# Graph attention with residual layer norm: transposed inputs, exponential rows of four batches at once, unrolled loops

## The edit

- x is also given transposed, adj only transposed, fc_w transposed by head; small constants come in two more arrays, all laid out on the host. The transposes of x on TensorE, their copy by ScalarE and the transposing transfers of adj go; adj is read through the casting transfer alone, into three buffers instead of two plus two.
- Batch 0 has its own exponential rows. After that the rows of four batches are made together: four products into one PSUM bank (32 partitions each), one maximum, one small product that picks the maxima, one exponential, one clamp, one store, four transposes.
- The sum of x over a batch is taken by ScalarE in a copy of its own; the four means of a group are four small products and one copy.
- All loops are unrolled in Python.
- Projections go half by half (four chunks for heads 0 to 3, then four for heads 4 to 7) through two PSUM banks instead of three, and a head waits only for its half.
- The copy x + 0.5 of ScalarE goes, since a layer norm takes a constant away.

```diff
-        adj_in = [sb(f"adj_in{q}", [P, NC, N], BF16) for q in range(2)]
-        adjT = [sb(f"adjT{q}", [P, NC, N], BF16) for q in range(2)]
+        adj = [sb(f"adj{n}", [P, NC, N], BF16) for n in range(3)]
-        ps_proj = [pb(f"ps_proj{n}", [P, 512]) for n in range(3)]
+        ps_proj = [pb(f"ps_proj{n}", [P, 512]) for n in range(2)]
+        ps_rows = pb("ps_rows", [P, 512])
...
-                    sp.dma_start_transpose(adjT[q][:, :, ic * P:(ic + 1) * P],
-                                           adj_in[q][:, ic, :]).then_inc(s_adjt[q], 16)
...
-            def xt_copy(b):
-                wait(act, s_xt_ps, b, 1, 1)
-                wait(act, s_xmean, b, 1, 0)
-                act.activation(xT[b[0]][:], ps_misc[:], ACT.Copy, accum_out=x_sum[:]).then_inc(s_xt, 1)
...
-            def xt(b):
-                q = b[0]
-                pe.wait_ge(s_x[q], b[1] * 16 + 16)
-                wait(pe, s_mean, b, 1, 0)
-                for c in range(NC):
-                    t = pe.transpose(ps_misc[:, c * P:(c + 1) * P], x_in[q][:, c, :], ident[:])
-                t.then_inc(s_xt_ps, 1)
...
+            def rows_of(group):
+                pe.wait_ge(s_exp, group + 1)
+                pe.wait_ge(s_xT[group % 2], 16 * (group // 2 + 1))
+                for n in range(GROUP):
+                    m = pe.matmul(ps_rows[LANE * n:LANE * (n + 1), :], w_rows[:], xT_sb[group % 2][:, n, :],
+                                  start=True, stop=True)
+                m.then_inc(s_rows_ps, 1)
...
+            def columns(group):
+                pe.wait_ge(s_min, group + 2)
+                pe.wait_ge(s_cols, group + 1)
+                for c in range(NC):
+                    t = pe.transpose(ps_misc[:, P * c:P * (c + 1)], rows[:, c * P:(c + 1) * P], ident)
+                t.then_inc(s_cols_ps, 1)
...
+                    pe.wait_ge(s_proj_a, NC + n - UNITS - 1)
+                pe.matmul(ps_proj[u % 2][:], xT_sb[(b // GROUP) % 2][:, b % GROUP, jc * P:(jc + 1) * P],
+                          V[:, HALF * half:HALF * (half + 1), :], start=True, stop=True).then_inc(s_proj_ps, 1)
...
+            for b in range(BATCHES):
+                group = b // GROUP + 1
+                for h in range(H):
+                    head(b, h)
+                    if b == 0:
+                        if h == 0:
+                            bias(0)
+                        if h == 2:
+                            columns(0)
+                        if h == 4:
+                            mean(0)
+                    if b % GROUP == 1 and group < GROUPS:
+                        if h == 0:
+                            rows_of(group)
+                        if h == 2:
+                            bias(group)
+                        if h == 6:
+                            columns(group)
+                    if b % GROUP == 2 and group < GROUPS and h == 2:
+                        mean(group)
+                    if b < LAST and 3 <= h <= 6:
+                        proj(b + 1, 2 * (h - 3))
+                        proj(b + 1, 2 * (h - 3) + 1)
...
+                    if h + AHEAD < H:
+                        weights(b, h + AHEAD)
...
+                        add_head(b, h - 1)
...
+                        if h == 3:
+                            statistics(b - 1)
...
                         invert_sums(b, h)
```

More of the change, by code:

```diff
@@ L32, with graph_attention_resnorm @@
 from concourse import mybir
-def graph_attention_resnorm(nc, x, adj, fc_w, fc_b, q_w, q_b, k_w, k_b, fp_w, fp_b, out):
+H = 8
+LANE = 32
+K_ROW, B_ROW = H, 2 * H
+SLOPE = 0.01
+LOG_LIFT = 60 * math.log(2.0)
+def graph_attention_resnorm(nc, x, xT, adjT, fcT, fp, small, mats, out):
     F32 = mybir.dt.float32
@@ L58, in graph_attention_resnorm @@
     FIRST = 2
[L59 to L60 removed]
+    MEAN_AFTER = 6
+    assert P == D and B_ROW + H <= LANE and BATCHES % GROUP == 0
     ctx = ExitStack()
@@ L71, in sem @@
             return ctx.enter_context(nc.semaphore(name))
[L74 to L98, removed]
+        fcT_sb = sb("fcT", [P, H, D])
+        fp_sb = sb("fp", [P, H, D])
+        small_sb = sb("small", [P, P + 10])
+        mats_sb = sb("mats", [P, 3, P])
+        fcb_cols = small_sb[:, 0:P]
+        qk_w = small_sb[:, P:P + 2]
+        qk_b = small_sb[:, P + 2:P + 4]
+        row_scale = small_sb[:, P + 4:P + 5]
+        row_shift0 = small_sb[:, P + 5:P + 6]
+        minus_half = small_sb[:, P + 6:P + 10]
+        ident, pick_max, fpb = (mats_sb[:, n, :] for n in range(3))
+        w_rows = sb("w_rows", [P, LANE])
+        c_parts = sb("c_parts", [P, 4])
+        c_sum = sb("c_sum", [P, 1])
+        row_shift = sb("row_shift", [P, 1])
         V = sb("V", [P, H, D])
@@ L127, in graph_attention_resnorm @@
         mean_rstd = sb("mean_rstd", [P, NC])
[L128 to L133, removed]
+        result = [sb(f"result{n}", [P, NC, D]) for n in range(2)]
+        first_dram = nc.dram_tensor("first_dram", [H, N], F32, kind="Internal").ap()
+        rows_dram = nc.dram_tensor("rows_dram", [2, P, N], F32, kind="Internal").ap()
@@ L146, in graph_attention_resnorm @@
[L146 to L157, removed]
+        s_fc = [sem(f"fc_w_loaded{n}") for n in range(2)]
@@ new lines, in graph_attention_resnorm @@
+        s_fp = [sem(f"fp_w_loaded{n}") for n in range(2)]
+        s_small = sem("small_constants_loaded")
+        s_mats = sem("matrices_loaded")
+        s_xT0 = sem("first_xT_loaded")
+        s_xT = [sem(f"xT_group_loaded{n}") for n in range(2)]
+        s_x = [sem(f"x_loaded{n}") for n in range(3)]
+        s_adj = [sem(f"adj_loaded{n}") for n in range(3)]
+        s_rst = sem("rows_stored")
+        s_C = [[sem(f"C_broadcast{n}_{part}") for part in range(2)] for n in range(2)]
+        s_out = [sem(f"out_stored{n}") for n in range(2)]
@@ L165, in graph_attention_resnorm @@
[L165 to L171, removed]
+        s_const = sem("out_const_ready")
         s_rows_ps = sem("rows_in_psum")
-        s_kmax = sem("k_max_steps")
+        s_rmax = sem("row_max_ready")
+        s_bias_ps = sem("row_bias_in_psum")
@@ L174, in graph_attention_resnorm @@
         s_bias = sem("row_bias_ready")
[L175 to L183, removed]
+        s_exp = sem("rows_exp_ready")
+        s_min = sem("rows_clamped")
+        s_cols_ps = sem("cols_in_psum")
@@ L213, in graph_attention_resnorm, with acc_steps, scaled, cols_count @@
         x_v = x.rearrange("b (c p) d -> b p c d", p=P)
-        adj_v = adj.rearrange("b (c p) n -> b p c n", p=P)
+        xT_v = xT.rearrange("b c n -> c b n")
+        adj_v = adjT.rearrange("b (c p) n -> b p c n", p=P)
         out_v = out.rearrange("b (c p) d -> b p c d", p=P)
[L221 to L250, removed]
+        STEPS = H + 1
+        def acc_steps(b, h):
+            return STEPS * b + h + 1 + (h > MEAN_AFTER)
+        def scaled(b):
+            c, at = (first_cols, 0) if b == 0 else (cols[(b // GROUP) % 2], LANE * (b % GROUP))
+            return c[:, :, at + K_ROW:at + K_ROW + H], c[:, :, at + B_ROW:at + B_ROW + H]
+        def cols_count(b):
+            return 1 if b == 0 else 2 + b // GROUP
+        def head_out(h, cs):
+            v = ps_head[h % 2][:, :, 0:2 * COLS].rearrange("p a (c m) -> p a c m", m=COLS)
+            return v[:, :, :, cs]
         block = ctx.enter_context(nc.Block())
@@ L255, in _, with spread @@
         def _(sp):
+            def spread(b, part):
+                heads = slice(0, FIRST) if part == 0 else slice(FIRST, H)
+                src = first_dram if b == 0 else rows_dram[(b // GROUP) % 2][LANE * (b % GROUP):LANE * (b % GROUP) + H, :]
+                flat = src[heads, :].unsqueeze(0).rearrange("a h n -> a (h n)")
+                sp.dma_start(C_bc[b % 2][:, heads, :].rearrange("p h n -> p (h n)"),
+                             flat.broadcast_to([P, (heads.stop - heads.start) * N])).then_inc(s_C[b % 2][part], 16)
@@ L286, in spread_R @@
-            def spread_R(b, part):
-                q = b[0]
-                if part == 0:
-                    wait(sp, s_rst, b, 16, 16)
-                    wait(sp, s_w, b, H * NC, -H * NC)
-                heads = slice(0, FIRST) if part == 0 else slice(FIRST, H)
-                src = R_dram[q:q + 1, heads, :].rearrange("a h n -> a (h n)")
-                sp.dma_start(R_bc[q][:, heads, :].rearrange("p h n -> p (h n)"),
-                             src.broadcast_to([P, (heads.stop - heads.start) * N])).then_inc(s_rbc[q][part], 16)
@@ L319, in _ @@
-            store_R((0, 0))
-            adj_waits((0, 0))
-            transpose_adj((0, 0), range(0, NC // 2))
-            spread_R((0, 0), 0)
-            transpose_adj((0, 0), range(NC // 2, NC))
-            spread_R((0, 0), 1)
-            body((0, 0))
-            with sp.Fori(0, BATCHES // 2 - 2) as i:
-                body((1, i))
-                body((0, i + 1))
-            for n in range(BATCHES - 3, BATCHES):
-                body((n % 2, n // 2))
+                sp.dma_start(fcT_sb[:, heads, :], fcT[:, heads, :]).then_inc(s_fc[n], 16)
```

(299 more changed lines are left out.)

711 lines of the change are left out of this document (250 added, 461 removed).

## The computation

```python
# x (16, 512, 128), adj (16, 512, 512) of 0 and 1 (1.6% ones), 8 heads of 128 columns, all float32
feat_proj = (feats @ fc_w + fc_b).reshape(bs, n, HEADS, dim).transpose(0, 2, 1, 3)
q = feat_proj @ q_w + q_b
k = feat_proj @ k_w + k_b
logits = q + jnp.swapaxes(k, -1, -2)
masked = logits + (1.0 - adj_mat[:, None]) * NEG
masked = jax.nn.leaky_relu(masked, negative_slope=0.01)
attn = jax.nn.softmax(masked, axis=-1)
out = attn @ feat_proj
out = out.transpose(0, 2, 1, 3).reshape(bs, n, HEADS * dim)
out = out @ fp_w + fp_b + feats
y = jax.nn.sigmoid(out)
result = layernorm(x + y, axis=-1)        # no affine part
```

## The kernel as it stood

| | |
|---|---|
| time, median of 3 runs | 651.03 us (650.46 to 652.9) |
| profiled execution: time, span | 650.74 us, 649.1 us |
| busy: TensorE, VectorE, ScalarE, GpSimd | 618.6, 564.1, 339.8, 50.6 us |
| first head product begins | 27.13 us |
| transposes of x begin, two successive batches | 303.53 us, 341.77 us |
| chain that ended last | TensorE 52%, VectorE 21% |

### One profiled run, no edit

How to read it: one execution, slowest core, us unless ns; L and a number is a source line. 1 busy time by engine, 2 the same in 40 slices (tenths; PEclk the granted TensorE clock), 3 DMA queues, 4 the chain that set the end, 5 groups by cost and what they waited for, 6 DMA issues and landing times.

```text
span 649.1 us, 14204 instructions
## 1 busy us (share of the span) xinstructions
PE 618.6 (95%) x4587; PEld 535.7 (83%) x4587; DVE 564.1 (87%) x1349; ACT 339.8 (52%) x1168; POOL 50.6 (8%) x57
## 2 busy tenths in 40 slices
PE   5869999999999999999999999999999999999993
PEld 3568888889888888988888898888878888898992
DVE  5796798978899888998989989898889979898895
ACT  3316366465555636565473655747365463746532
POOL 1200001010000101010010100101010010101001
PEclk9979999999999999999999999999999999999997
DMA  6637035071533507153160714416053440706001
GB/s 138 181 63 177 5 112 118 5 192 34 163 65 111 117 2 185 42 163 66 45 169 14 184 45 138 90 52 161 16 164 63 144 84 11 186 17 163 18 1 33
DMA packets 66755, 60.65 MB, mean 93 GB/s; under 512 B 36362, under 2 KB 62227, under 8 KB 64659
## 3 DMA queue, kind: packets, MB, share of 16 engines
q1 hardware_dynamic: 58258, 51.79, 28.0%
q0 software_dynamic: 8448, 8.39, 8.7%
HBM read 55.71 MB, written 4.46 MB: 93 GB/s over the span
## 4 chain that ended last, share of the span: by engine, by line
PE 52%; DVE 21%; issue 9%; SPq 7%; DMA 6%; ACT 3%; DVEq 1%; POOL 0%; POOLq 0%; ACTq 0%
PE ps_head L633 38%; DVE W L794 14%; PE ps_proj L595 10%; SPq L279 6%; DMA adjT<-adj_in 4%; DVE acc L822 3%; PE ps_misc L575 2%; ACT z L451 2%; ACT xT L414 1%; DVE row_sum L808 1%; DMA k_bc<-in_L_gnn_k_w 1%; PE ps_misc L580 1%; DVE row_inv L810 1%; SPq L293 1%; DVEq L242 1%
## 5 line engine op out<-in xcount | busy, mean ns | idle before, releaser
L633 PEld LDWEIGHTS ps_head<-G,W 128*128 128x128 f32 x4096 | 471.7, 193 | 42.5 <-issue 32.4
L633 PE MATMUL ps_head<-G,W 128*128 128x129 f32 x4096 | 479.8, 276 | 7.2 <-ACT z L451 5.4
L794 DVE SCALAR_TENSOR_TENSOR W<-R_bc,BS,adjT 128x512 f32<-128x512 f32 x512 | 359.8, 764 | 37.1 <-DMA adjT<-adj_in 24.5
L451 ACT ACTIVATE z<-ps_head,row_inv 128x128 f32<-128x128 f32 x508 | 146.2, 378 | 278.6 <-DVE row_inv L810 278.6
L432 ACT ACTIVATE G<-ps_proj,BS 128x128 f32<-128x128 f32 x496 | 136.1, 411 | 5.6 <-PE ps_proj L595 5.6
L595 PE MATMUL ps_proj<-V,xT 128*128 128x512 f32 x256 | 121.0, 595 | 0.0
L822 DVE TENSOR_TENSOR acc<-z,acc 128x512 f32<-128x512 f32 x111 | 75.7, 682 | 2.7 <-ACT z L451 2.7
L595 PEld LDWEIGHTS ps_proj<-V,xT 128*128 128x128 f32 x256 | 43.3, 191 | 32.4 <-issue 24.9
L361 POOL TENSOR_TENSOR rstd<-var_eps,minus_half 128x4 f32<-128x4 f32 x15 | 15.5, 1032 | 559.5 <-DVE var_eps L851 559.5
L808 DVE TENSOR_SCALAR row_sum<-ps_head 128x4 f32<-128x4 f32 x127 | 19.8, 156 | 13.3 <-PE ps_head L633 12.8
L810 DVE RECIPROCAL row_inv<-row_sum 128x4 f32<-128x4 f32 x127 | 22.6, 178 | 4.4
(11 more groups left out here) (84 smaller groups left out, 163.9 us busy)
## 6 DMA issues: line engine op xcount, KB each, us to landing
R_bc<-R_dram SPq DMA_DIRECT2D x16, 1536.0 KB, 7.7
adj_in<-in_adj POOLq DMA_DIRECT2D x16, 512.0 KB, 5.8
R_bc<-R_dram SPq DMA_DIRECT2D x16, 512.0 KB, 4.2
x_in<-in_x SPq DMA_DIRECT2D x16, 256.0 KB, 2.9
out<-result SPq DMA_DIRECT2D x15, 256.0 KB, 2.3
adjT<-adj_in SPq DMA_TRANSPOSE x64, 6.0
fcw<-in_L_gnn_fc_w SPq DMA_DIRECT2D x2, 256.0 KB, 4.1
fpw<-in_L_gnn_fp_w SPq DMA_DIRECT2D x1, 512.0 KB, 5.9
```

The costliest lines, as they stand in the source:

```text
L451: a = act.activation(z[h % 2][:, ic, :], head_out(h, slice(0, D))[:, ic // 2, ic % 2, :], ACT.Copy, scale=row_inv[h % 2][:, ic:ic + 1])
L633: m = pe.matmul(ps_head[h % 2][:, ic // 2, o:o + COLS], W[h % NP][:, jc, ic * P:(ic + 1) * P], G[b[0]][:, jc, h, :], start=jc == 0, stop=j ...
L794: dve.scalar_tensor_tensor(out=W[h % NP][:, jc, :], in0=R_bc[q][:, h, :], scalar=BS[q][:, jc, H + h:H + h + 1], in1=adjT[q][:, jc, :], op0 ...
```

## Expected

TensorE was taken to bound the steady part, so only its work and waits counted: 651 us less 22 for TensorE and 3 at the start, plus 5 for the lost bank, gives 631; predicted 630 us, range 616 to 642.

## Measured

Faster: a run takes 5.3% less time than it did.

The changed kernel takes 617.28 us (616.3 to 617.61) against 651.2 us in the same series: a ratio of 0.9473, 95% interval 0.9452 to 0.9495, 33.9 us less. The profiled execution took 617.61 us, with a span of 615.7 us instead of 649.1.

The account below looks back on a forecast made before the run.

Parts of the forecast that it names:

- The bound and the direction: Steady part: TensorE bounds it, busy 515.61 of 520 us; the kernel gets faster by over 0.5%, chance 0.90.
- transposes of x: On TensorE: the change takes them all away, saving 10.1 us.
- transposes of exponentials: On TensorE: three of four go, saving 7.6 of 10.1 us.
- wait for the copied transposes of x: On TensorE, ahead of the row products: this wait goes, saving 4.4 us.
- row products: On TensorE, making the rows of logits: they stay the same in number, so no saving was counted.
- means and maxima: Small products on TensorE: the mean products stay the same in number; nothing was counted.
- waits for projection banks, behind the start: TensorE with two PSUM banks instead of three: an added wait of 0.3 us per batch, 5 us in all.
- start: Before the first head, then at 27.13 us: fewer steps but more bytes loaded ahead, 3 us saved.
- end: After the last head: the prediction's sum had no term for it.
- VectorE's relief: VectorE no longer waits 24.5 us for the transposed adjacency; mostly off TensorE's path, so nothing counted directly.
- the wait for the first scaled head: TensorE's single wait near the start: its 5.4 us remain, as VectorE still makes four heads' weights first.

## Afterwards

### Why the prediction was right, and where it was short

The forecast was 630 us, from 616 to 642; the kernel took 617.28 us, 33.9 us less than before where 21 were forecast.

**The bound and the direction were right.** The prediction read from 515.61 busy us of 520 that TensorE bounds the steady part, and counted only its work and waits. After the change it is busy in 562.00 of 562.00 us. The main cause of the gain is that TensorE has fewer microseconds of small products and waits between the heads: 29.8 of the 33.4 us of span are found there. Run by run, unrolling the loops alone gave 3.4 us, loading x transposed as well 8.3 more (while VectorE went on waiting 33.1 us for the adjacency), loading the adjacency transposed as well 1.7 more. The changed kernel with its row products spread over all columns lies another 12.3 us below that, and the narrow row products give the last 8.0. No run takes the 12.3 us apart. By TensorE's starts about 5 are transposes of exponentials, 6 row products that stand in a row of four or moved ahead of the first head, 1.1 and 2.5 lie at the start and at the end, and about 2 are lost again, on the means and at the lower clock behind the third head.

Set beside the forecast's terms, in us of gain (a minus is a loss):

| term | forecast | measured on TensorE |
|---|---|---|
| transposes of x | 10.1 | 6.1 |
| transposes of exponentials | 7.6 | 5.3 |
| wait for the copied transposes of x | 4.4 | 5.4 |
| row products, with the late starts around them | 0 | 13.0 |
| means and maxima | 0 | -0.7 |
| waits for projection banks, behind the start | -5 | 0.7 |
| start | 3 | 1.0 |
| end | 0 | 2.5 |

**The step that was wrong: row products priced by their number.** The prediction said that the row products stay the same in number and so put their saving at nothing. Their number hardly changed (16 before, 17 after). But four products of 32 columns, written to four separate groups of 32 PSUM partitions, ran beside each other: 0.99 us for four batches, as long as one batch took. Between the third head and the last, the row products and the late starts around them went from 16.6 to 3.6 us, 13.0 us that the sum lacked. Running side by side is 6.7 of these: with the same four products widened by zeros to all 128 columns, four took 3.43 us and the changed kernel 625.29 us, 8.0 us more (the rest of the 8.0 lies at the start). The other 6.3 come from the grouping: a product that stood alone between heads cost 0.99 us and 0.19 around it, one in a row of four wide ones 0.86 (3.9 us over 12 products), and the products of two batches moved ahead of the first head (2.4 us). Of products side by side the Trainium skill states in "TensorEngine Tiling (Array Packing)", section "Tiling Modes", that without row tiling the array can work as four independent tiles of 128x32, and its section "Overview" gives up to four times the speed. The trace agrees: four took 0.99 us side by side and 3.43 one after the other, a factor of 3.5.

**That the range held owes something to luck.** 617.28 us lies 1.3 us inside it. The missing 13.0 us of the row products nearly equal the 13 us between forecast and result only because the other errors cancel: the two kinds of transposes and the start were put 8.3 us too high, the banks, the end and the wait 9.2 us too low. The transposes were priced by their busy time (10.1 us for 16 batches), which counts overlaps and the batches at the start; from start to start they cost 0.44 us each.

**The wait for the transposed x was mis-sized.** It was put at 4.4 us, from the waits that the profile attributes. From start to start TensorE lost 6.7 us ahead of the row products, of which 1.3 stay when nothing is awaited, so 5.4 were the wait. Most of it came from the loops: the kernel before, only unrolled, waited 1.5 us there and took 647.61 us, 3.4 less. In the timeline ScalarE's copy of the transposes stands behind its scaling of the last head, which waits for VectorE; VectorE waited 12.1 us in six places at the loops' ends for no event that the profile shows, and these waits are gone without loops. That VectorE's lateness carried over to the copy fits, but was not isolated. Of such ends the Trainium skill says, in "Runtime: NRT & Kernel Launch", section "Instruction fetch mechanics", that a taken branch out of the loaded window has its target fetched before work goes on. The trace agrees as far as it goes: VectorE stood still for up to 2.2 us there, with one 8 KB packet of the kind "instruction" in each of the six waits; that the packet was VectorE's is not shown.

**The lost projection bank cost nothing in the steady part.** 5 us had been added for it, because with three banks TensorE's weight loads already waited 7.4 us for them. Those waits hardly touched TensorE's products: from start to start the projections cost 103.8 us before and 103.1 after, and 103.1 already where the loops were only unrolled, with three banks. With two banks TensorE waited 1.2 us for them, all in batch 0. VectorE, which has to invert a head's sums before ScalarE gets to the copies, is ahead now: it waits 42.0 us for TensorE's heads where it waited 12.8. That this keeps the two banks free is read from the trace; no run had three banks in the changed kernel.

**VectorE's relief was rightly counted as nothing.** Without its 33.1 us of waits for the transposed adjacency the unrolled kernel with x loaded transposed gained 1.7 us, and TensorE's starts show it won before 52 us; in the steady part one wait became another.

**The start and the end.** 3 us were forecast for the start. The first head begins later, at 28.26 instead of 27.13 us, behind the two-bank waits and a wait of 2.50 us for VectorE's first weights; the kernel before with its loops only unrolled, and three banks, begins it at 28.21, and why was not traced. By the third head 1.0 us is won: the wait for the first scaled head, which the prediction let stand at 5.4 us, fell to 3.8. The end was left out of the sum, and 2.5 us were won there: before, ScalarE scaled the last head but one only after the normalization of the batch before, and VectorE waited 2.73 us for it; now the scaling comes first and VectorE waits 0.61.

### What to carry to other kernels

When the engine that bounds a stretch is busy in all of it, price a change by what it takes from that engine, and read a step's price from one start to the next, since busy time counts overlaps and the waits view names only a part. Do not price products by their number alone: here four narrow ones that went to different groups of 32 output partitions ran at the same time, and three of the four were free. A term that the sum puts at nothing needs a reason as much as the others do. Waits of an engine that is ahead move elsewhere when they are taken away.

### What the runs showed of the hardware that was not expected

Four float32 products with 32 stationary columns, 128 rows deep and 512 columns long, took 0.99 us together when they went to different groups of 32 PSUM partitions; four that filled all 128 columns took 3.43 us; one of 48 columns, standing between heads, took 0.99 us. Beside the narrow ones, of 32 or 48 columns, the full products of the heads stood further apart: 0.09 us more before and 0.10 more after, where the wide ones left no such gap; one such place cost as much for four products as for one. A record lasted about 0.6 us in all of these forms, so only busy time against the sum of durations, or the starts, tell the concurrency.
